# The last attention group of a two-layer transformer kernel runs its tail in two halves of 256 queries

**Profiler page.** The page is one execution under the profiler, slowest core; times in us unless marked ns, Lnnn a source line. Parts: engine busy times, 40 slices in busy tenths (PEclk is TensorE's granted clock), DMA queues, the critical chain, the costliest instruction groups (busy, mean ns, idle before and its releaser), DMA issues.

```text
span 499.5 us, 9732 instructions
## 1 busy us (share of the span) xinstructions
PE 433.6 (87%) x3286; PEld 296.5 (59%) x3286; DVE 346.2 (69%) x992; ACT 232.0 (46%) x375; POOL 144.5 (29%) x135
## 2 busy tenths in 40 slices
PE   0897999999997998986789698986969999979895
PEld 0776769669674765866734345442537888734343
DVE  5941575789732665788699979749496777747973
ACT  2352350430524553251000764764685666588782
POOL 1200000005714000588286000077720000047760
PEclk9998999999998999999789898988998999999998
DMA  8990000000100221001600000011111223211220
GB/s 257 358 378 8 1 0 1 2 1 30 51 28 21 76 79 49 22 22 28 261 9 0 1 2 0 2 49 49 54 52 49 85 85 85 64 42 52 75 82 25
DMA packets 37672, 31.65 MB, mean 63 GB/s; under 512 B 4224, under 2 KB 35328, under 8 KB 37376
## 3 DMA queue, kind: packets, MB, share of 16 engines
q1 hardware_dynamic: 31616, 22.20, 14.0%
q0 software_dynamic: 3072, 6.30, 4.4%
q10 hardware_dynamic: 2944, 2.59, 1.7%
HBM read 18.75 MB, written 12.32 MB: 62 GB/s over the span
## 4 chain that ended last, share of the span: by engine, by line
PE 59%; DVE 29%; ACT 6%; issue 3%; DMA 2%; ACTq 0%; DVEq 0%
PE ps L864 8%; PE ps L512 6%; PE ps L495 6%; PE ps L1133 5%; PE ps L489 4%; PE ps L997 3%; PE ps L1110 3%; PE ps L1040 3%; PE ps L504 3%; DMA arenaA<-in_wfc 2%; PE ps L1048 2%; PE ps L482 2%; DVE arenaA L1516 2%; ACT arenaA L841 2%; PE ps L1008 2%
## 5 line engine op out<-in xcount | busy, mean ns | idle before, releaser
L841 ACT ACTIVATE arenaA<-ps 128x1024 f32<-128x1024 f32 x60 | 59.9, 1032 | 22.2 <-PE ps L1115 20.3
L667 POOL DMA_INDIRECT xs<-sorted_y,slot x32 | 32.0, 1001 | 127.2 <-DMA sorted_y<-yb 118.5
L755 ACT ACTIVATE arenaA<-ps 128x1024 f32<-128x1024 f32 x32 | 32.8, 1025 | 69.0 <-PE ps L864 69.0
L661 POOL DMA_INDIRECT sorted_x<-xn,slot x32 | 32.0, 1001 | 64.2 <-DVE slot L1405 54.7
L560 DVE TENSOR_TENSOR act<-sg,ps 128x256 f32<-128x256 f32 x62 | 26.1, 421 | 34.7 <-ACT sg L432 33.8
L512 PEld LDWEIGHTS ps<-experts,aT 128*128 128x128 f32 x248 | 35.1, 192 | 20.7 <-issue 19.6
L661 POOL DMA_INDIRECT sorted_x<-xs,slot x16 | 15.8, 985 | 104.3 <-DVE xs L1522 99.7
L512 PE MATMUL ps<-experts,aT 128*128 x248 | 39.2, 281 | 2.5 <-ACT aT L436 2.5
L1133 PE MATMUL ps<-arenaA,arenaC 128*32 128x256 f32 (+2 forms) x480 | 40.9, 402 | 0.4 <-DVE arenaA L1655 0.4
L864 PE MATMUL ps<-high,low 128*128 128x512 f32 x144 | 39.2, 411 | 0.0
L1110 PE MATMUL ps<-arenaA 64*128 64x512 bf16 (+3 forms) x256 | 32.2, 312 | 6.0 <-ACT arenaA L841 3.4
(11 more groups left out here) (208 smaller groups left out, 915.1 us busy)
## 6 DMA issues: line engine op xcount, KB each, us to landing
experts<-in_experts SPq DMA_DIRECT2D x2, 3072.0 KB, 15.1
xb<-sorted_x SPq DMA_DIRECT2D x62, 64.0 KB, 1.8
sorted_y<-yb SPq DMA_DIRECT2D x62, 64.0 KB, 1.6
sorted_x<-zero SPq DMA_DIRECT2D x1, 2496.0 KB, 24.5
sorted_x<-zero SPq DMA_DIRECT2D x1, 1472.0 KB, 17.6
x<-in_x SPq DMA_DIRECT2D x4, 256.0 KB, 6.2
out_x<-x SPq DMA_DIRECT2D x4, 256.0 KB
const<-in_const ACTq DMA_DIRECT2D x1, 640.0 KB, 11.4
```

The costliest lines, as they stand in the source:

```text
L661: pool.indirect_dma_start(out=xs_dr[l][:, :], out_offset=bass.IndirectOffsetOnAxis(slot[l + k][:, c:c + 1], 0), in_=src(c), in_offset=None ...
L667: pool.indirect_dma_start(out=dst(c), out_offset=None, in_=y_dr[l][:, :], in_offset=bass.IndirectOffsetOnAxis(slot[l + k][:, c:c + 1], 0)) ...
L755: nc.scalar.activation(dst, pair_banks(n), fn).then_inc(unit_out, 1)
L841: nc.scalar.activation(p_tile(n).rearrange("p (a n) -> p a n", a=2), pair_banks(n), ACT.Exp, scale=float(1.0 / np.sqrt(np.float32(HD)))).t ...
```

**Timings so far.**

- median of 3 runs: 499.47 us (496.55 to 501.05)
- the profiled execution: 501.36 us, span 499.5 us
- mean granted TensorE clock: 0.958
- PE busy: 433.6 us, 87% of the span
- DVE busy: 346.2 us, 69%
- ACT busy: 232.0 us, 46%
- last group's value products end (chain of waits): 491.07 us
- last store, issued to end of span: 496.9 to 499.5 us

**Task.**

```python
xn = _layernorm(x)
x = x + _L1_attn_ref(xn, w_qkv, w_o) + _L1_ffn_ref(xn, Wg, W1, W2, W3)

# _L1_attn_ref, q and k normalized and rotated
scores = einsum('bhqd,bhkd->bhqk', q, k) / sqrt(HD)
attn = softmax(where(causal, scores, -1e30))
out = einsum('bhqk,bhkd->bhqd', attn, v)
return out.transpose(0, 2, 1, 3).reshape(B, T, H * HD) @ w_o
```

**Modification.** The last group's value products are split at query 256: half 0 goes to bank 5 and half 1 to bank 7, and the step of key chunk 1, which spans the split, becomes two steps. From there each half has its own eviction, transposes, division, transposes, eviction, output matmuls, addition and store, in banks 6 and 4. Both evictions of the half products run on ScalarE, as the one before did. On TensorE both halves' transposes stand behind the last value product. The last batch's output is stored by two transfers of 128 KB where one of 256 KB was. All other groups are as before.

```diff
@@ -280,6 +280,9 @@
         ot_ps, ao_set = sem("ot_ps"), sem("ao_set")
         aoT_ps, aoT_out = sem("aoT_ps"), sem("aoT_out")
         p_cut = sem("p_cut")
+
+        half_pv, half_o, half_t, half_ao = sem("half_pv"), sem("half_o"), sem("half_t"), sem("half_ao")
+        half_aoT_ps, half_aoT, half_wo, half_x = sem("half_aoT_ps"), sem("half_aoT"), sem("half_wo"), sem("half_x")
         wo_ps, wo_out = sem("wo_ps"), sem("wo_out")
         fin, stored = sem("fin"), sem("stored")
 
@@ -405,6 +408,36 @@
                 store(0, t)
             for r, q in enumerate(s["st"]):
                 sp.wait_ge(q, 16 * (1 + len(range(r, n, DEPTH))))
+
+        HALF = N // 2
+
+        def half_columns(hf):
+            return slice(hf * HALF, (hf + 1) * HALF)
+
+        def pv_bank_of_half(hf):
+
+            return (4 + (GROUPS - 1) % 2, 7)[hf]
+
+        def work_bank_of_half(hf):
+
+            return (6, 4)[hf]
+
+        LAST_PV = {0: [(0, 1, 0, 0, HALF, 0)], 1: [(0, 1, 0, HALF, N, 1)], 2: [(2, 3, 1, P, HALF, 0), (2, 3, 1, HALF, N, 1)],
+                   3: [(2, 3, 3, 3 * P, N, 1)], 4: [(4, 4, 2, HALF, N, 1)]}
+
+        def half_evacs(sc):
+
+            for hf in range(2):
+                sc.wait_ge(half_pv, hf + 1)
+                if hf == 0:
+                    sc.wait_ge(ot_ps, GROUPS - 2)
+                nc.scalar.activation(osb[:, (GROUPS - 1) % 2, half_columns(hf)], bank(pv_bank_of_half(hf))[:, half_columns(hf)],
+                                     ACT.Copy).then_inc(half_o, 1)
+            sc.wait_ge(wo_ps, B - 1)
+            for hf in range(2):
+                sc.wait_ge(half_aoT_ps, hf + 1)
+                nc.scalar.activation(aoT[:, half_columns(hf)], bank(work_bank_of_half(hf))[:, 0:HALF],
+                                     ACT.Copy).then_inc(half_aoT, 1)
 
         def o_evac(sc, gi):
             sc.wait_ge(pv_done, (gi + 1) * NT)
@@ -617,11 +650,15 @@
                 sp.wait_ge(gathered[0][b], 16 * CPB)
             sp.dma_start(experts[:], experts1_d).then_inc(experts_in[1], 16)
             block_dmas(sp, 1)
-            for b in range(B):
+            for b in range(B - 1):
                 sp.wait_ge(fin, b + 1)
                 sp.dma_start(out_d[b].rearrange("(c p) d -> p c d", p=P),
                              x[:, b * CPB:(b + 1) * CPB, :]).then_inc(stored, 16)
-            sp.wait_ge(stored, 16 * B)
+            for hf in range(2):
+                sp.wait_ge(half_x, hf + 1)
+                sp.dma_start(out_d[B - 1][hf * HALF:(hf + 1) * HALF].rearrange("(c p) d -> p c d", p=P),
+                             x[:, C - CPB + 2 * hf:C - CPB + 2 * hf + 2, :]).then_inc(stored, 16)
+            sp.wait_ge(stored, 16 * (B + 1))
 
 
         @blkctx.gpsimd
@@ -850,9 +887,9 @@
                 if gi == G1 - 1:
                     sc.wait_ge(top_set, 2)
                     nc.scalar.activation(wts[1][:], wts[1][:], ACT.Exp).then_inc(score_set, 1)
-                if gi + 1 in (BLOCKS_AFTER, GROUPS):
+                if gi + 1 == BLOCKS_AFTER:
                     o_evac(sc, gi)
-            ao_evac(sc, B - 1)
+            half_evacs(sc)
 
 
         @blkctx.tensor
@@ -1116,7 +1153,61 @@
                                                 stop=(hh, kc, bk, col) in TILES[t][-2:])
                 last.then_inc(s_ps, 1)
 
+            def last_pv_step(k):
+
+                gi, b, g = GROUPS - 1, B - 1, G1 - 1
+                if k == 0:
+                    pe.wait_ge(o_out, gi - 1)
+                if k == 1:
+                    pe.wait_ge(piece_out, len(PIECES))
+                    pe.wait_ge(wo_out, B - 1)
+                for t0, t2, kc, q0, q1, hf in LAST_PV[k]:
+                    if masked_by_pe(gi):
+                        pe.wait_ge(p_set, gi * NT + t2 + 1)
+                    else:
+                        pe.wait_ge(p_cut, (gi - BLOCKS_AFTER) * NT + t2 + 1)
+                    for hh in range(HPG):
+                        t = t2 if hh >= 2 else t0
+                        for head, key, bk, col in TILES[t]:
+                            if (head, key) == (hh, kc):
+                                c0 = bk * 512 + col + q0 - kc * P
+                        last = nc.tensor.matmul(bank(pv_bank_of_half(hf))[VW * hh:VW * hh + VW, q0:q1],
+                                                v9[:, b * CPB + kc, g, :], p_tile(gi * NT + t)[:, c0:c0 + q1 - q0],
+                                                start=(k == hf), stop=((hf, k, q1) in ((0, 2, HALF), (1, 4, N))))
+                    if (hf, k) in ((0, 2), (1, 4)):
+                        last.then_inc(half_pv, 1)
+
+            def half_chain():
+
+                for hf in range(2):
+                    pe.wait_ge(half_o, hf + 1)
+                    if hf == 0:
+                        pe.wait_ge(ao_set, GROUPS - 1)
+                    else:
+                        pe.wait_ge(o_out, GROUPS - 1)
+                    for i in range(2):
+                        c = 2 * hf + i
+                        last = nc.tensor.transpose(bank(work_bank_of_half(hf))[:, i * P:(i + 1) * P],
+                                                   osb[:, (GROUPS - 1) % 2, c * P:(c + 1) * P], ident)
+                    last.then_inc(half_t, 1)
+                for hf in range(2):
+                    pe.wait_ge(half_ao, hf + 1)
+                    for i in range(2):
+                        last = nc.tensor.transpose(bank(work_bank_of_half(hf))[:, i * P:(i + 1) * P], ao[:, 2 * hf + i, :],
+                                                   ident)
+                    last.then_inc(half_aoT_ps, 1)
+                for hf in range(2):
+                    pe.wait_ge(half_aoT, hf + 1)
+                    for i in range(2):
+                        c = 2 * hf + i
+                        last = nc.tensor.matmul(bank(work_bank_of_half(hf))[:, HALF + i * D:HALF + (i + 1) * D],
+                                                aoT[:, c * P:(c + 1) * P], wo[:], start=True, stop=True)
+                    last.then_inc(half_wo, 1)
+
             def pv_step(gi, k):
+                if gi == GROUPS - 1:
+                    last_pv_step(k)
+                    return
                 b, g = divmod(gi, G1)
                 t0, t2, kc, q0, q1 = PV_STEPS[k]
                 if k == 0 and gi >= 2:
@@ -1245,9 +1336,7 @@
                     score_tile(n + 2)
                     pe.wait_ge(blk[1]["aT"], NB1 + 1)
                     pe.wait_ge(blk[1]["yb"], NB1 + 2)
-            o_transposes(GROUPS - 1)
-            ao_transposes(B - 1)
-            wo_matmuls(B - 1)
+            half_chain()
 
 
         @blkctx.vector
@@ -1744,9 +1833,20 @@
                         pack_steps[step](q)
                     if (gi, t) == (2, 4):
                         place(1)
-            sync()
-            divide(GROUPS - 1)
-            wo_add(B - 1).then_inc(fin, 1)
+            for hf in range(2):
+                v.wait_ge(half_t, hf + 1)
+                src = bank(work_bank_of_half(hf))[:, 0:HALF].rearrange("p (c h w) -> p c h w", c=2, w=VW)
+                rs = rsum[:, hf * 2 * HPG:(hf + 1) * 2 * HPG].rearrange("p (c h) -> p c h", c=2)
+                link(V.reciprocal(rs, src[:, :, :, HD]))
+                dst = ao[:, 2 * hf:2 * hf + 2, :].rearrange("p c (h d) -> p c h d", d=HD)[:, :, (G1 - 1) * HPG:G1 * HPG, :]
+                V.tensor_tensor(dst, src[:, :, :, 0:HD],
+                                rs.rearrange("p c (h o) -> p c h o", o=1).broadcast_to([P, 2, HPG, HD]),
+                                ALU.mult).then_inc(half_ao, 1)
+            for hf in range(2):
+                v.wait_ge(half_wo, hf + 1)
+                chunks = x[:, C - CPB + 2 * hf:C - CPB + 2 * hf + 2, :]
+                V.tensor_tensor(chunks, chunks, bank(work_bank_of_half(hf))[:, HALF:N].rearrange("p (c d) -> p c d", c=2),
+                                ALU.add).then_inc(half_x, 1)
 
 _INS = ["x", "wq", "wk", "wvT", "wfc", "gamma", "beta", "gate", "shg", "shu", "shd", "experts0",
         "wqkv", "wo", "wgT", "experts1", "const"]
```

**Outcome.** Change in run time: -0.4%.

The changed kernel took 496.12 us, the median of 22 runs (493.46 to 498.83), beside 498.22 us for the kernel before in 22 runs (495.21 to 501.05). The ratio is 0.996, with a 95% interval from 0.9943 to 0.9977: 2.0 us, between 1.1 and 2.8. The profiled execution has a span of 496.4 us, against 499.5.

A forecast was written before the change was run, and what follows sets the result against it. It took the last 8.4 us as bound by a chain of single instructions, not throughput. The addition ending 1.9 to 2.0 us earlier and 0.4 from the store made 2.3 of 499.5: 497.2 us, range 494.9 to 499.4.

The forecast's parts named there:

- one chain of stages: Last 8.4 us, after the value products: single instructions on all 512 queries, each engine idle while the next works; halves overlap.
- The sizes of the overlap: Tail worked forward from 491.1: half 1's division ends 492.6, second eviction 493.4, addition near 494.9 against 496.85, 1.9 to 2.0 earlier.
- What it said can't be won: TensorE's order: half 0's transposes stand behind all value products, though its own end about a microsecond earlier; only its eviction is hidden.
- the clock: Output matmuls, granted clock 0.67: starting them 1.5 earlier may keep the higher level, worth up to 0.4 us.
- The split step: Last group's value products: four extra matmuls from splitting a step, charged about 0.1 us.
- The store: Last store, behind the last addition: it moves half the bytes, so about 0.4 of its 2.65 us goes.
- The way to a slower end: Two stores share a queue; the second waiting for the first ends at 499.7, with doubled handoffs about 500.2; slower by over 1%: 0.03.
- The sum: Whole gain at the kernel's end: 2.3 us of 499.5, under half a per cent; chance 0.91 of staying within 1%.

**Why the prediction was right, and where a term was off.**

**The tail was one chain of stages.** The prediction said that after the last value products the kernel is a chain of single instructions, each on all 512 queries, with every engine idle while the next one works, and that two halves of 256 queries (half 0 and half 1) would let them overlap. The overlap of the halves is the main cause of the gain: 1.76 us of the 2.67 by which the end came closer to the last product in the traces. From the end of the products to the end of the last addition 5.78 us passed before and 3.54 after. With the halves kept, in the same banks, but each stage made to wait for both halves of the stage ahead of it, the tail took 6.52 us and the kernel's ratio to the kernel before was 0.9989 (0.9952 to 1.0026). The interval of that ratio is wide enough to hold the changed kernel's 0.996 too; it is the tail that shows that small instructions and more banks give nothing by themselves.

**The sizes of the overlap.** With extra matmuls in the waits of the kernel before, which keep TensorE's clock up, its tail took 5.30 us; against 3.54 at the same clock that leaves 1.76 us for the overlap. Counted from the end of the products, the prediction had half 1's division end after 1.5 us, its second transposes after 1.9 and its second eviction after 2.3; they ended after 1.42, 1.90 and 2.32. In part this is luck. The 0.1 us charged for splitting the products was not spent, nor the 0.1 for half 1's division waiting behind half 0's, while each pair of transposes with its handoffs took 0.48 to 0.49 for 0.4. A half eviction at 0.38, a half addition at 0.42 and a division at near 0.5 were right (0.38, 0.42, 0.48). Behind that eviction the prediction's end was late: it allowed 0.9 to 1.2 us to the end of the output matmuls and 1.5 to the end of the last addition, and they took 0.78 and 1.22.

**What it said can't be won.** TensorE takes its work in order, so half 0's transposes stand behind half 1's products, and only its eviction is hidden there. The trace shows just that: half 0's eviction starts 1.06 us before the last product ends, its transposes only as that product ends. With this eviction held back until all products were done the tail took 4.04 us, so hiding it gives 0.50.

**The term that was off: the clock was left out of the sum.** The prediction named up to 0.4 us for output matmuls that might keep the higher clock, and then summed 2.3 without it. It came in full. Before, the granted clock was 1.00 until 495.0 us and 0.50 from there on, in the middle of the output matmuls, after a stretch in which TensorE was busy for 1.83 of 3.93 us; they took 1.64 us. After, it stays at 1.00, the 2.4 GHz level, and they take 1.23. With the kernel before kept busy by extra matmuls alone (2.71 of the 3.38 us ahead of the output matmuls) they took 1.16 at 1.00 and the tail lost 0.48 us. The Trainium skill ("TensorE: Matmul & The Clock Gate", section "Part 1: The HAM clock gate") describes a clock that goes by how busy the engine has recently been; these runs agree, with 1.83 of 3.93 us busy ahead of the fall and 2.71 of 3.38 where there was none. The reason that the prediction gave was another, an earlier start of the output matmuls. In the kernel kept busy they started no earlier than before (3.42 us after the products, and 3.41), so the extra work is enough; whether an earlier start alone would be, no run separates. Either way the clock's gain is here a consequence of the overlap, which both closes TensorE's gaps (2.81 of 3.56 us busy) and brings the output matmuls forward: where each stage waited for both halves, with nothing else changed, the clock fell again (0.56 under the output matmuls, which took 1.94 us).

**The split step cost nothing.** The prediction charged 0.1 us for four more matmuls of the value products. The last burst of these products took 1.91 us before, in 32 records of the trace, and 1.91 after, in 40.

**The store.** The prediction gave about 0.4 us for half the bytes behind the last addition and did not say from what; it was the right size. (The last store of the kernel before moved its bytes at up to 289 GB/s, at which 128 KB take 0.45 us, an estimate from its trace.) The time from there to the end of the span was 2.65 us before, 2.2 after, and 2.69 with the one store of 256 KB put back into the changed kernel.

**The way to a slower end.** The second of two stores on one queue might have waited for the first to land. It did not: issued half a microsecond apart, each landed 1.8 to 1.9 us after its issue.

**The sum.** Overlap 1.76, clock 0.48 and store 0.43 make 2.67 us, the whole difference in the two traces from the last product to the end (8.43 to 5.76). The first two share out one difference of tails (5.78 to 3.54), with the clock taken first, so that they add up is no check. The prediction's 2.3 is 0.4 short: 0.3 of it lies in the output matmuls and the last addition, where the clock stayed up, the rest in the store and in rounding. The measured ratio of 0.996 means 2.0 us, with 1.1 to 2.8 as its interval, so the times can't tell 2.3 and 2.67 apart. The predicted 497.2 us started from a median of three runs, 499.47; over 22 runs the kernel before took 498.22, which is 1.25 lower and alone more than the 1.1 from the prediction to the 496.12 measured. The range from 494.9 to 499.4 would have held the unchanged kernel too, so the time says little for the mechanism; the traces do. Under 1% was right for the reason given: the change reaches 8.4 us of 499.5.

**What stays open.** Two profiled executions of kernels that are alike up to the last product differed by 1.8 us there (490.64 and 488.81 us). What moves the stretch ahead of the tail was not tried. The parts of the tail come from one trace of each kernel. A fall of the clock under the output matmuls was seen in one trace of the kernel before and one of the changed kernel with each stage waiting for both halves; whether every run of the kernel before pays for it, and every run of the changed kernel escapes it, is not shown. Behind the last matmul the clock may not follow the tail's work alone: over the store it was granted at 1.00 in the changed kernel with its output stored by one transfer, and at 0.85 with half 0's first eviction held back, though TensorE was idle there in both.

**What to carry to other kernels.**

A tail in which each engine hands one whole result to the next takes the sum of its stages; cut the data in two and let the halves run one stage apart, with banks and semaphores of their own, so that no stage waits for the half it doesn't need. Cutting without the overlap costs time (6.52 against 5.78 us here). Look at TensorE's granted clock in such a tail before costing it: gaps between short bursts can lower it, and closing them pays a second time.

**What the runs showed of the hardware that was not expected.**

- The granted clock of the kernel before fell from 1.00 to 0.50 at 495.0 us, during its output matmuls (494.48 to 496.13) and not in an idle stretch. With eight extra matmuls of 128 columns in each of three waits (about 0.6 us a wait) it was 1.00 under the output matmuls, and 0.92 over the 3.30 us behind them.
- Cutting one value product of 384 columns into 128 and 256, for four heads, added eight records of the trace and no time to the burst (1.91 us both).
- Two instructions of one kind behind each other took less than twice one: two evictions of 0.38 us took 0.66 and two additions of 0.42 took 0.75 where each stage waited for both halves.
- A store of 128 KB landed 1.8 to 1.9 us after its issue, one of 256 KB 2.3 to 2.4 us, and of two stores of 128 KB issued 0.52 us apart the second did not wait for the first.
